# Attention order with the exponentials ahead of ScalarE's copies, and head mixing with queries and keys projected first

## The chip, the cores and the metric

The kernel runs on the 8 NeuronCores of one Trainium2 chip, as one launch. The batch of 16 images is split: each core takes two and computes their whole network alone; nothing passes between cores. The time is device microseconds of the slowest core. A core has five engines with a queue each, and each queue runs in program order: TensorE (PE; its weight loads are listed as PEld), VectorE (DVE), ScalarE (ACT), GpSimd (POOL) and SyncE (SP), which here issues nearly all DMAs. The engines meet only through semaphores that the program counts by hand.

## What is computed

Each image gives 16 image tokens and 128 text tokens of 192 numbers, 144 tokens in all. The reference then runs, each with a layer norm before and a residual add behind it:

1. layer 0: causal attention with 12 heads of 16;
2. layer 1: attention with 12 heads, whose queries, keys and values get a routed low-rank addition (two experts of eight, by a softmax gate);
3. a layer that attends over the 12 heads of each token, not over tokens ("head mixing" below), with two softmaxes whose results are combined with the factors 1 and lambda;
4. a feed-forward layer with one shared and eight routed experts.

```
qkv = x @ W_attn.T
q1, q2 = (q[:, :, :, 0], q[:, :, :, 1])          # two halves of a head's 16 coordinates
k1, k2 = (k[:, :, :, 0], k[:, :, :, 1])
s = einsum('bnqd,bnkd->bnqk', q, k) / sqrt(8);  a = softmax(s)
y = (o1 - lam_full * o2) * (1.0 - LAMBDA_INIT)
```

## The kernel before, in words

**Attention, both layers.** The two images of a core are called b = 0 and 1. PSUM has eight banks, four for each image: image b owns banks 4b to 4b + 3. Queries 0 to 127 of an image are handled by three groups of four heads (`scores_a`, L1132, g = 0, 1, 2), and the last 16 queries of all heads by one block, the tail (`scores_b`, L1148). For each group TensorE writes scores into two banks, VectorE takes the negative row maxima (`maxima_a`, L741), ScalarE takes exponentials with the row sums (`exp_a`, L444: four instructions and four reads of the sum), TensorE transposes the four heads' probabilities (`transposes_a`, L1157), and VectorE (`transposed_a`, L752) or ScalarE (`transposed`, L461) copies them out of PSUM. The copies of groups (0, 0), (1, 0) and (0, 2) are VectorE's, the others ScalarE's. For the tail there are `maxima_b`, `exp_b`, then `normalise_tail` (L763: reciprocal L766, scaling L768, a product with the head mask L772), `transposes_b` on TensorE (L1167) and `transposed_b` on VectorE (L776). `factors` (L757) and `transposes_x` (L1184) turn the reciprocal sums of the other queries; `values` (L1193) multiplies with the values; `output`, the output projection (L1284) and the residual follow. The values are projected by `values_in` (L1116) into the banks named by `VALUE_BANKS` and copied out by `values_out` on VectorE (L728).

**What sets the order.** Each engine's list is written out by hand: TensorE's in L1209 to L1286, VectorE's in L800 to L853, ScalarE's in L471 to L500. A bank is used several times within a layer, so a writer waits for the readers of the use before. Three such waits matter here: `scores_a(l, 1, 0)` and `scores_a(l, 1, 1)` wait for `v_ready`, as banks 4 to 7 hold the projected values until `values_out`; the third group of an image waits for that image's second group of exponentials (L1134); and `transposes_a(l, b, 1)` writes the bank from which the copy of group 0 reads:

```
if g == 1:
    pe.wait_ge(pt_dve[b], 2 * l + 1 if b == 0 else l + 1)      # L1160
```

`pt_dve[1]` is raised by `transposed_a(l, 1, 0)` alone. `keep_clock` (L980) puts matmuls on constant data between the others, and nobody reads what they write.

**Head mixing.** The 288 tokens of a core are three tiles of 96. For each tile TensorE projects queries and keys (384 columns) into one bank and values (192 columns) into another (L1291); ScalarE copies them to SBUF in a head-innermost layout (L504, L508 to L510) and scales the queries; VectorE multiplies all pairs of heads, half of the 16 coordinates at a time (`mix_pairs`, product in L293); TensorE sums the products over the coordinates (`sum_scores`, L1299) except that VectorE halves those of tile 1 first; VectorE and ScalarE do the softmaxes (`mix_softmax_in`, L863, to `mix_softmax_out`, L871); VectorE multiplies with the values (L311), TensorE sums (`sum_values`, L1307) and projects (`mix_project`, L1314).

**Beside it** GpSimd splits expert weights into two parts (L371 to L396), at any time and without PSUM; SyncE issues the next expert's weights when a buffer comes free.

Of the kernel before, what the change touches and what calls it, by code (L numbers as in the profile page):

```python
# [29 lines left out]
HD = D // H  # L30
# [41 lines left out]
MEAN_BANKS = [7, 2]  # L72
VALUE_BANKS = [4, 6]
SPREAD_BANK = [6, 6, 3]
# [7 lines left out]
def program(nc, a, out):  # L82
    ctx = ExitStack()
    with ctx:
# [87 lines left out]
        def part(n_rows, first, pattern=None, **sizes):  # L172
# [63 lines left out]
        down_lora, disp_ready, disp_done, disp_sb, ad_ready, adrep_ready = (  # L236
            sem(n) for n in ("down_lora", "disp_ready", "disp_done", "disp_sb", "ad_ready", "adrep_ready"))
        mix_proj, mix_qk, mix_copied, prod_dve, score_sum = (
            sem(n) for n in ("mix_proj", "mix_qk", "mix_copied", "prod_dve", "score_sum"))
# [20 lines left out]
        def bank(b, n):  # L260
            return 4 * b + n
# [147 lines left out]
        def _(act):  # L409
# [61 lines left out]
            for l in range(2):  # L471
# [21 lines left out]
                exp_b(l, 0)  # L493
                transposed(l, 0, 1)
                exp_a(l, 1, 2)
                exp_b(l, 1)
                transposed(l, 1, 1)
                transposed(l, 1, 2)
# [5 lines left out]
            for i in range(NT):  # L504
                act.wait_ge(mix_proj, i + 1)
                qk_in = ps[0:TR, 2 * i, 0:2 * D].rearrange("p (n a r) -> p n r a", n=2, a=H)
                qk_out = qkvt[:, i, 0:2, :].rearrange("p n (r a) -> p n r a", a=H)
                nc.scalar.mul(qk_out[:, 0], qk_in[:, 0], QSCALE[2])  # L508
                copy(qk_out[:, 1], qk_in[:, 1]).then_inc(mix_qk, 1)
                copy(qkvt[:, i, 2, :], ps[0:TR, 2 * i + 1, 0:D]).then_inc(mix_copied, 1)  # L510

            def mix_exponents(i):
                act.wait_ge(mix_sub, i + 1)
                fn(mix[:, i], mix[:, i], ACT.Exp).then_inc(mix_exp, 1)

# [59 lines left out]
        def _(dve):  # L575
# [105 lines left out]
            dve.wait_ge(qt_copied, 1)  # L681
            for b in range(G):
                queries_b(b)
            nc.vector.memset(coef[:, 0:H], 1.0 - LAMBDA_INIT)
# [115 lines left out]
            for l in range(2):  # L800
# [17 lines left out]
                if l == 1:  # L818
                    for b in range(G):
# [4 lines left out]
                        if b == 0:  # L824
                            dve.wait_ge(q_done, 3)
                            ts(q[:, 1], ps[0:R, 1, 0:N], QSCALE[l], None, ALU.mult).then_inc(q1_ready, 1)
                maxima_a(l, 0, 0)
                values_out(l, 0)
                maxima_a(l, 0, 1)
                values_out(l, 1)  # L830
                if l == 1:
                    dve.wait_ge(q_ready, 2)
                    dve.wait_ge(q1_ready, 1)
                    for b in range(G):
                        queries_b(b)
                maxima_a(l, 1, 0)
                maxima_a(l, 1, 1)
                transposed_a(l, 0, 0)
                maxima_a(l, 0, 2)
                maxima_b(l, 0)  # L840
                transposed_a(l, 1, 0)
                maxima_a(l, 1, 2)
                maxima_b(l, 1)
                normalise_tail(l, 0)
                transposed_a(l, 0, 2)
                transposed_b(l, 0)
# [12 lines left out]
            def mix_pairs(i, half):  # L859
                dve.wait_ge(mix_qk, i + 1)  # L860
                head_pairs(tt, i, half).then_inc(prod_dve, 1)
# [115 lines left out]
        def _(pe):  # L977
# [189 lines left out]
            def transposes_b(l, b):  # L1167
                pe.wait_ge(pb_ready[b], l + 1)
                pe.wait_ge(pt_act[b], l + 1 if b == 0 else 2 * l + 1)
                dst = ps[:, bank(b, TAIL_T), :]  # L1170
# [13 lines left out]
            def transposes_x(l, b):  # L1184

                pe.wait_ge(inv_ready[b], l + 1)
                dst = ps[:, bank(b, SPREAD_T), :]
                for c in range(C):
                    ins = tr(dst[0:R, c * 128:(c + 1) * 128],
                             inv_x[:, b, c * HC:(c + 1) * HC, :].rearrange("p h r -> p (h r)"), ident)  # L1190
                ins.then_inc(tx_done[b], 1)

            def values(l, b, c):  # L1193

                pe.wait_ge(pt_dve[b] if b == 0 else pt_act[b], 2 * l + 2)
                pe.wait_ge(ptb_ready[b], l + 1)
                dst = ps[0:R, bank(b, VALUES), c * T:(c + 1) * T]
# [11 lines left out]
            for l in range(2):  # L1209
# [33 lines left out]
                scores_a(l, 0, 0)  # L1243
                values_in(l, 0, slice(l, 2))
                pe.wait_ge(k_ready, 2 * l + 1)
                scores_a(l, 0, 1)
                values_in(l, 1)
                pe.wait_ge(v_ready, G * l + 1)
                if l == 1:
                    pe.wait_ge(kbd_ready, 3)  # L1250
                scores_a(l, 1, 0)
                pe.wait_ge(v_ready, G * l + 2)
                scores_a(l, 1, 1)
                transposes_a(l, 0, 0)
                scores_a(l, 0, 2)
                scores_b(l, 0)
                transposes_a(l, 0, 1)
                transposes_a(l, 1, 0)
                scores_a(l, 1, 2)
                scores_b(l, 1)  # L1260
                transposes_a(l, 1, 1)
                transposes_a(l, 0, 2)
                keep_clock(3, bank(0, VALUES))
# [27 lines left out]
            for i in range(NT):  # L1291
                for c in range(C):
                    pe.wait_ge(y_ready, 2 * 2 + c + 1)
                    for bk, cols in ((2 * i, slice(0, 2 * D)), (2 * i + 1, slice(2 * D, 3 * D))):
                        ins = mm(ps[0:TR, bk, 0:cols.stop - cols.start], y[0:R, c, i * TR:(i + 1) * TR],
                                 w_qkv[2][0:R, c, cols], start=c == 0, stop=c == C - 1)
                ins.then_inc(mix_proj, 1)

# [14 lines left out]

            def mix_project(i):  # L1314

                cols = slice(i * TR, (i + 1) * TR)
                for c in range(C):
                    pe.wait_ge(mix_out, C * i + c + 1)
                    for bk, first, last in ((6, 0, DA), (7, DA, DA + 2 * DB)):
                        ins = mm(ps[:, bk, cols], w_mix[:, c, first:last], o[:, c, cols], start=False,  # L1320
                                 stop=i == NT - 1 and c == C - 1)
                        if i == NT - 1 and c == C - 1:
                            ins.then_inc(proj_done, 1)

            for i in range(NT):
                if i == 1:
                    pe.wait_ge(halves_done, 1)
                    sum_scores(1, slice(0, 2 * H * H), HD // 4).then_inc(score_sum, 1)
                    continue
                for half in range(2):  # L1330
                    pe.wait_ge(prod_dve, 2 * i + half + 1)
                    ins = sum_scores(i, slice(half * H * H, (half + 1) * H * H))
# [7 lines left out]
            sum_values(1, 0)  # L1340
            mix_project(0)
            pe.wait_ge(av_dve, C + 2)
            sum_values(1, 1)
            keep_clock(2, 5)
            pe.wait_ge(halves_done, 2)
            sum_values(2, 0, H // 2)
            mix_project(1)
            pe.wait_ge(halves_done, 3)
            sum_values(2, 1, H // 2)
            mix_project(2)  # L1350

# [180 lines left out]
```

## Time and profile before

| | |
|---|---|
| median of 3 runs | 206.11 us (205.69 to 207.0) |
| the profiled execution's own time | 204.07 us |
| its span on the slowest core (core 3) | 202.2 us (200.4 to 202.2 over the cores) |
| PE busy | 188.3 us (93% of the span) |
| DVE busy | 142.8 us (71%) |
| ACT busy | 73.5 us (36%) |
| POOL busy | 44.6 us (22%) |

The span is the time from the first to the last instruction of that core; the execution's own time has some 2 us outside it. All times of the trace are microseconds from the start of the span. PE's busy share contains the fillers of `keep_clock` (28.4 us) and overlaps of pipelined matmuls, so it isn't the share in which TensorE is needed. Layer 0's attention lies at 28.6 to 53.4 us, layer 1's at 69 to 94.7 (its norm and routing before that), head mixing at 101 to 132.5, the experts from 144.7 on.

### The profile page before, as it was taken

The numbers are of one execution on the slowest core, as the hardware profiler recorded it, in microseconds if no ns is written. First come the engines' busy times: TensorE is split into PE (matmuls) and PEld (weight loads), VectorE is DVE, ScalarE is ACT, GpSimd is POOL, SyncE is SP. The second block draws the span as 40 slices with busy tenths as digits, with TensorE's granted clock in tenths as the row PEclk, the third lists the DMA queues.
The fourth block names the chain that finished last, engine by engine and source line by source line (L and its number), as shares of the span: only waits on it lengthen the run. The fifth ranks groups of instructions, "written<-read, shape, count | busy, mean of one in ns | idle before, by whom it ended". The sixth has DMA issues, their size and how long they took to land.

```text
span 202.2 us, 3782 instructions; the slowest of 8 cores (200.4 to 202.2 us)
## 1 busy us (share of the span) xinstructions
PE 188.3 (93%) x1416; PEld 149.4 (74%) x1416; DVE 142.8 (71%) x369; ACT 73.5 (36%) x242; POOL 44.6 (22%) x95
## 2 busy tenths in 40 slices
PE   7785999999999999899999998999999999999992
PEld 2362666866757675577669898866899999999991
DVE  0856577796556658874549999726868996998573
ACT  2110316961004266920121011021626745673330
POOL 4000039999700699900000000000000000000000
PEclk9999999999999999999999999999999999999999
DMA  6899999263500087170000000000000268000001
GB/s 148 208 315 250 288 259 237 56 168 110 108 0 0 2 213 174 43 191 26 0 3 0 0 3 0 0 0 3 0 2 5 74 144 211 2 0 0 3 0 44
DMA packets 7591, 16.64 MB, mean 82 GB/s; under 512 B 1524, under 2 KB 2740, under 8 KB 7574
## 3 DMA queue, kind: packets, MB, share of 16 engines
q1 hardware_dynamic: 7158, 16.22, 31.5%
q8 instruction: 11, 0.18, 0.4%
q10 hardware_dynamic: 416, 0.20, 0.3%
q14 instruction: 6, 0.05, 0.1%
HBM read 16.19 MB, written 0.22 MB: 81 GB/s over the span
## 4 chain that ended last, share of the span: by engine, by line
PE 61%; DVE 24%; DMA 7%; ACT 3%; SPq 2%; issue 2%; DVEq 0%
DMA work<-in_wtok 7%; PE ps L983 6%; DVE work L293 4%; PE ps L1387 3%; DVE work L311 3%; PE ps L1391 3%; PE ps L1390 3%; PE ps L1389 3%; PE ps L1388 3%; PE ps L1141 3%; PE ps L1125 2%; PE ps L1204 2%; PE ps L1037 2%; PE ps L1284 2%; PE ps L1107 2%; PE ps L1402 2%
## 5 line engine op out<-in xcount | busy, mean ns | idle before, releaser
L983 PE MATMUL ps<-filler 128*128 128x512 bf16 x102 | 28.4, 398 | 1.8 <-POOL ones_d L359 1.3
L450 ACT ACTIVATE work<-ps,nmax 128x128 f32<-128x128 f32 (+1 forms) x48 | 18.4, 531 | 8.6 <-DVE nmax L743 8.6
L543 ACT ACTIVATE work<-ps 128x288 f32<-128x288 f32 x27 | 11.0, 412 | 24.4 <-PE ps L1391 24.3
L983 PEld LDWEIGHTS ps<-filler 128*128 128x128 bf16 x102 | 9.9, 104 | 11.7 <-issue 2.9
L1387 PE MATMUL ps<-y_hi,wa_hi 128*128 128x288 f32 x54 | 16.6, 307 | 0.3 <-DVE work L926 0.3
L924 DVE TENSOR_TENSOR work<-work,ps 128x288 f32<-128x288 f32 x24 | 10.9, 452 | 8.1 <-ACT work L543 7.1
L1391 PE MATMUL ps<-y_lo,wb 128*128 128x288 f32 x54 | 15.9, 295 | 0.0
L1390 PE MATMUL ps<-y_hi,wb 128*128 128x288 f32 x54 | 15.9, 295 | 0.0
L1388 PE MATMUL ps<-y_lo,wa_hi 128*128 128x288 f32 x54 | 15.9, 294 | 0.0
L1389 PE MATMUL ps<-y_hi,wa_lo 128*128 128x288 f32 x54 | 15.9, 294 | 0.0
L382 POOL TENSOR_TENSOR wb<-raw_b,wb 64x192 fp32r<-64x192 f32 x20 | 11.3, 596 | 13.3 <-DVE adrep L815 13.0
L926 DVE TENSOR_TENSOR work<-work,ps 128x288 f32<-128x288 f32 x27 | 12.2, 453 | 1.1 <-DVE work L924 0.2
L1310 PE MATMUL ps<-const,work 96*96 96x96 f32 x120 | 11.2, 250 | 1.2 <-DVE work L311 0.8
L930 DVE TENSOR_TENSOR hid_lo<-work,hid_hi 128x288 fp32r<-128x288 f32 x27 | 12.2, 452 | 0.1
L1310 PEld LDWEIGHTS ps<-const,work 96*96 96x96 f32 x120 | 10.7, 165 | 2.1 <-DVE work L311 1.0
L450 ACT ACTIVATION_READ_ACCUMULATOR work<-ps,nmax 128x1 f32 x48 | 11.9, 249 | 0.0
L549 ACT CAST hid_hi<-work 128x288 fp32r<-128x288 f32 x27 | 11.5, 426 | 1.1 <-DVE work L926 1.1
L371 POOL TENSOR_TENSOR wa_lo<-raw_a,wa_hi 128x192 fp32r<-128x192 f32 x20 | 11.3, 598 | 0.5 <-POOL wb L382 0.2
L1387 PEld LDWEIGHTS ps<-y_hi,wa_hi 128*128 128x128 f32 x54 | 10.1, 187 | 0.6 <-DVE work L926 0.6
L1388 PEld LDWEIGHTS ps<-y_lo,wa_hi 128*128 128x128 f32 x54 | 10.2, 188 | 0.0
L1389 PEld LDWEIGHTS ps<-y_hi,wa_lo 128*128 128x128 f32 x54 | 10.2, 188 | 0.0
L1390 PEld LDWEIGHTS ps<-y_hi,wb 128*128 128x128 f32 x54 | 10.1, 188 | 0.0
(269 smaller groups left out, 447.4 us busy)
## 6 DMA issues: line engine op xcount, KB each, us to landing
raw_a<-in_wgu_a SPq DMA_DIRECT2D x9, 384.0 KB, 3.8
raw_b<-in_wgu_b SPq DMA_DIRECT2D x9, 384.0 KB, 5.3
work<-in_wtok SPq DMA_DIRECT2D x5, 576.0 KB, 10.6
raw_d<-in_wdn SPq DMA_DIRECT2D x9, 288.0 KB, 6.2
w_qkv<-in_w_qkv SPq DMA_DIRECT2D x3, 432.0 KB, 13.5
work<-in_tok_x SPq DMA_DIRECT2D x1, 480.0 KB, 3.8
w_out<-in_w_out SPq DMA_DIRECT2D x2, 144.0 KB, 12.0
lora_b<-in_lora_b SPq DMA_DIRECT2D x1, 288.0 KB
```

Of the source, the lines that this page charges most:

```text
L371: tt(wa_lo[:, s, n, f], raw_a[:, r, n, f], wa_hi[:, s, n, f].bitcast(F32), ALU.subtract)
L450: ins = fn(pa[:, b, hh // HC, 0:KEYS[l], hh % HC], src, ACT.Exp, bias=nmax[:, b, hh:hh + 1], accum_out=total[:, b, hh:hh + 1])
L549: copy(hid_hi[:, j % 4], u_hid[:, j % 4]).then_inc(hidhi_ready, 1)
L926: tt(u_hid[:, i], (t_hid if e else s_hid)[:, i], ps[:, up_bank, 0:N], ALU.mult).then_inc(up_used, 1)
L930: tt(hid_lo[:, j % 4], u_hid[:, j % 4], hid_hi[:, j % 4].bitcast(F32), ALU.subtract)\
L983: mm(ps[:, bk, :], full(filler), filler[:, :].unsqueeze(1).to_broadcast([128, 4, 128]), start=True, stop=True)
L1310: ins = mm(ps[0:R, 2 * i + c, 0:TR], prod[i][:, b * D + c * R:b * D + (c + 1) * R], ident[0:TR, 0:TR], start=b == 0, stop=b == terms - 1)
L1387: mm(dst, wa_hi[:, s, n, cols], y_hi[:, 0], start=True, stop=False)
L1388: mm(dst, wa_hi[:, s, n, cols], y_lo[:, 0], start=False, stop=False)
L1389: mm(dst, wa_lo[:, s, n, cols], y_hi[:, 0], start=False, stop=False)
L1390: mm(dst, wb[:, s, n, cols], y_hi[:, 1], start=False, stop=False)
L1391: mm(dst, wb[:, s, n, cols], y_lo[:, 1], start=False, stop=True).then_inc(done, 1)
```

## The change

In attention, all three engines get another order, the same in both layers. On TensorE the value projection of the second image moves from ahead of its scores to behind all scores; that of the first image is cut in two parts around `scores_a(l, 0, 1)` (in layer 1 its first part stands ahead of all scores, as before); the transposes of groups (0, 1), (1, 0) and (0, 2) move behind all scores, and a wait for the second `values_out` stands ahead of those of group (1, 0). The two value banks are exchanged, so that the first image's values lie in bank 6 and the second's in bank 4. On VectorE `values_out(l, 1)` moves behind all maxima, `queries_b(1)` behind the second image's first two maxima, and `transposed_a(l, 1, 0)` behind `normalise_tail(l, 0)`. On ScalarE `transposed(l, 0, 1)` moves behind the last exponentials; the wait for it moves from `transposes_b` to `transposes_x`, and to `values`.

In head mixing each tile's queries and keys are projected ahead of its values, with a semaphore each; ScalarE copies queries and keys together, one half of the coordinates at a time, and VectorE's products of a half wait for that half alone. The scaling of the queries moves into the exponential. `mix_project` is split into its two chunks, which are placed one by one between the sums; the last two fillers go.

```diff
-VALUE_BANKS = [4, 6]
+VALUE_BANKS = [6, 4]
...
                 exp_a(l, 0, 2)
                 exp_b(l, 0)
-                transposed(l, 0, 1)
                 exp_a(l, 1, 2)
                 exp_b(l, 1)
+                transposed(l, 0, 1)
                 transposed(l, 1, 1)
...
-                nc.scalar.mul(qk_out[:, 0], qk_in[:, 0], QSCALE[2])
-                copy(qk_out[:, 1], qk_in[:, 1]).then_inc(mix_qk, 1)
+                for half in range(2):
+                    r = slice(half * HD // 2, (half + 1) * HD // 2)
+                    copy(qk_out[:, :, r], qk_in[:, :, r]).then_inc(mix_qk, 1)
+                act.wait_ge(mix_v, i + 1)
                 copy(qkvt[:, i, 2, :], ps[0:TR, 2 * i + 1, 0:D]).then_inc(mix_copied, 1)
...
-                fn(mix[:, i], mix[:, i], ACT.Exp).then_inc(mix_exp, 1)
+                fn(mix[:, i], mix[:, i], ACT.Exp, scale=QSCALE[2]).then_inc(mix_exp, 1)
...
-            for b in range(G):
-                queries_b(b)
+            queries_b(0)
...
                 maxima_a(l, 0, 0)
+                maxima_a(l, 0, 1)
                 values_out(l, 0)
-                maxima_a(l, 0, 1)
-                values_out(l, 1)
+                maxima_a(l, 1, 0)
+                maxima_a(l, 1, 1)
                 if l == 1:
                     dve.wait_ge(q_ready, 2)
                     dve.wait_ge(q1_ready, 1)
-                    for b in range(G):
-                        queries_b(b)
-                maxima_a(l, 1, 0)
-                maxima_a(l, 1, 1)
+                    queries_b(0)
+                queries_b(1)
                 transposed_a(l, 0, 0)
                 maxima_a(l, 0, 2)
                 maxima_b(l, 0)
-                transposed_a(l, 1, 0)
                 maxima_a(l, 1, 2)
                 maxima_b(l, 1)
+                values_out(l, 1)
                 normalise_tail(l, 0)
+                transposed_a(l, 1, 0)
                 transposed_a(l, 0, 2)
                 transposed_b(l, 0)
...
-                dve.wait_ge(mix_qk, i + 1)
+                dve.wait_ge(mix_qk, 2 * i + half + 1)
...
             def transposes_b(l, b):
                 pe.wait_ge(pb_ready[b], l + 1)
-                pe.wait_ge(pt_act[b], l + 1 if b == 0 else 2 * l + 1)
...
             def transposes_x(l, b):
                 pe.wait_ge(inv_ready[b], l + 1)
+                pe.wait_ge(pt_act[b], l + 1 if b == 0 else 2 * l + 1)
...
                 pe.wait_ge(pt_dve[b] if b == 0 else pt_act[b], 2 * l + 2)
+                if b == 0:
+                    pe.wait_ge(pt_act[0], l + 1)
...
                 scores_a(l, 0, 0)
-                values_in(l, 0, slice(l, 2))
+                if l == 0:
+                    pe.wait_ge(yrep_ready, 1)
+                    values_in(l, 0, slice(0, 1))
                 pe.wait_ge(k_ready, 2 * l + 1)
                 scores_a(l, 0, 1)
-                values_in(l, 1)
-                pe.wait_ge(v_ready, G * l + 1)
+                values_in(l, 0, slice(1, 2))
                 if l == 1:
                     pe.wait_ge(kbd_ready, 3)
                 scores_a(l, 1, 0)
-                pe.wait_ge(v_ready, G * l + 2)
+                pe.wait_ge(v_ready, G * l + 1)
                 scores_a(l, 1, 1)
                 transposes_a(l, 0, 0)
                 scores_a(l, 0, 2)
                 scores_b(l, 0)
-                transposes_a(l, 0, 1)
-                transposes_a(l, 1, 0)
                 scores_a(l, 1, 2)
                 scores_b(l, 1)
+                values_in(l, 1)
+                transposes_a(l, 0, 1)
+                pe.wait_ge(v_ready, G * l + 2)
+                transposes_a(l, 1, 0)
+                transposes_a(l, 0, 2)
                 transposes_a(l, 1, 1)
-                transposes_a(l, 0, 2)
                 keep_clock(3, bank(0, VALUES))
                 transposes_b(l, 0)
...
-                for c in range(C):
-                    pe.wait_ge(y_ready, 2 * 2 + c + 1)
-                    for bk, cols in ((2 * i, slice(0, 2 * D)), (2 * i + 1, slice(2 * D, 3 * D))):
+                for bk, cols, done in ((2 * i, slice(0, 2 * D), mix_proj), (2 * i + 1, slice(2 * D, 3 * D), mix_v)):
+                    for c in range(C):
+                        pe.wait_ge(y_ready, 2 * 2 + c + 1)
...
-                ins.then_inc(mix_proj, 1)
+                    ins.then_inc(done, 1)
...
+                pe.wait_ge(mix_qk, 2 * i + 2)
                 for half in range(2):
                     pe.wait_ge(prod_dve, 2 * i + half + 1)
...
             sum_values(1, 0)
-            mix_project(0)
+            mix_project(0, 0)
+            mix_project(0, 1)
             pe.wait_ge(av_dve, C + 2)
             sum_values(1, 1)
-            keep_clock(2, 5)
+            mix_project(1, 0)
+            mix_project(1, 1)
             pe.wait_ge(halves_done, 2)
             sum_values(2, 0, H // 2)
-            mix_project(1)
+            mix_project(2, 0)
             pe.wait_ge(halves_done, 3)
             sum_values(2, 1, H // 2)
-            mix_project(2)
+            mix_project(2, 1)
```

## Rows read from the trace of the kernel before

**Rows 1.** The chain that ended last: start us, length us, engine, tile, line.
```profile
43.84 0.36 DVE work L779
...
47.43 0.51 PE ps L1180 x4
...
86.30 0.36 DVE work L779
...
87.23 0.69 PE ps L1204 x12
...
103.95 5.17 DVE work L293 x4
```
**Rows 2.** Timeline, TensorE, layer 0: start us, length us, instruction; idle before it.
```profile
29.81 0.82 PE L1125 MATMUL ps<-w_qkv,y 97*128 97x192 f32 x4
...
31.21 0.70 PE L1141 MATMUL ps<-work,q 32*128 32x256 f32 x4
...
38.64 0.70 PE L1141 MATMUL ps<-work,q 32*128 32x256 f32 x4
...
40.14 1.29 PE L1163 MATMUL ps<-const,work 128*128 128x128 f32 x8
41.27 0.81 PE L983 MATMUL ps<-filler 128*128 128x512 bf16 x3
42.21 0.39 PE L1172 MATMUL ps<-const,pb 96*128 96x96 f32 x2
...
43.29 0.51 PE L1180 MATMUL ps<-const,work 96*96 96x16 f32 x4 [0.26 <-DVE work L772]
```
**Rows 3.** Timeline, VectorE, layer 0.
```profile
31.37 0.41 DVE L733 COPY va<-ps 128x96 f32<-128x96 f32 x2
...
34.54 0.69 DVE L743 TENSOR_REDUCE nmax<-ps 128x4 f32<-128x512 f32 x1 [0.21 <-PE ps L1144]
...
38.75 0.69 DVE L754 COPY work<-ps 128x512 f32<-128x512 f32 x1 [0.67 <-PE ps L1163]
...
40.72 0.15 DVE L766 RECIPROCAL inv_b<-total_b 96x2 f32<-96x2 f32 x1
...
43.16 0.68 DVE L754 COPY work<-ps 128x512 f32<-128x512 f32 x1
```
**Rows 4.** Timeline, ScalarE, layer 0: the first exponentials of two groups that follow each other.
```profile
36.65 0.50 ACT L450 ACTIVATE work<-ps,nmax 128x128 f32<-128x128 f32 x1
...
38.02 0.54 ACT L450 ACTIVATE work<-ps,nmax 128x128 f32<-128x128 f32 x1
```
**Rows 5.** Timeline, layer 1.
```profile
73.13 0.92 PE L1125 MATMUL ps<-w_qkv,y 97*128 97x192 f32 x4
...
75.50 0.76 PE L1141 MATMUL ps<-work,q 32*128 32x288 f32 x4
...
81.27 0.75 PE L1141 MATMUL ps<-work,q 32*128 32x288 f32 x4
...
82.40 0.76 PEld L1163 LDWEIGHTS ps<-const,work 128*128 128x128 f32 x5
...
83.11 0.15 DVE L766 RECIPROCAL inv_b<-total_b 96x2 f32<-96x2 f32 x1
```
**Rows 6.** Timeline, head mixing.
```profile
101.24 5.98 PE L1295 MATMUL ps<-w_qkv,y 96*96 96x384 f32 x24
...
103.38 0.33 ACT L508 ACTIVATE work<-ps 96x192 f32<-96x192 f32 x1 [6.12 <-PE ps L1295]
...
107.06 9.94 PE L1302 MATMUL ps<-work,const 96*96 96x144 f32 x72
...
111.69 0.45 DVE L867 TENSOR_REDUCE work<-ps 96x24 f32<-96x288 f32 x1
```
**Rows 7.** Timeline, TensorE, head mixing: the longest idle time from 20 us on.
```profile
122.31 2.28 PE L1310 MATMUL ps<-const,work 96*96 96x96 f32 x24 [0.79 <-DVE work L311]
```
**Rows 8.** Groups by line, TensorE, first 4.2 us: busy us, mean ns | idle before.
```profile
L983 PE MATMUL ps<-filler 128*128 128x512 bf16 x7 | 3.2, 630 | 1.3 <-POOL ones_d L359 1.3
```

More of the change, by code:

```diff
@@ L237, in program @@
             sem(n) for n in ("down_lora", "disp_ready", "disp_done", "disp_sb", "ad_ready", "adrep_ready"))
+        mix_v = sem("mix_v")
         mix_proj, mix_qk, mix_copied, prod_dve, score_sum = (
@@ L1312, in sum_values, with mix_project @@
                 ins.then_inc(av_sum, 1)
-            def mix_project(i):
+            def mix_project(i, c):
                 cols = slice(i * TR, (i + 1) * TR)
[L1317 to L1323, printed above, removed]
+                pe.wait_ge(mix_out, C * i + c + 1)
+                for bk, first, last in ((6, 0, DA), (7, DA, DA + 2 * DB)):
+                    ins = mm(ps[:, bk, cols], w_mix[:, c, first:last], o[:, c, cols], start=False,
+                             stop=i == NT - 1 and c == C - 1)
+                    if i == NT - 1 and c == C - 1:
+                        ins.then_inc(proj_done, 1)
             for i in range(NT):
```

## The prediction

> **What bounds the kernel now.** I read the chain of waits in order of time first, then the timeline of each engine in the three stretches that the change touches. The last part of either attention layer is a relay of VectorE and TensorE. In layer 0 VectorE works through both tails without a break up to 47.4, where TensorE takes over with the second image's tail product at 47.43 [rows 1] and is the bound to the layer's end. In layer 1 the hand-over is one step earlier: VectorE's copies of the first image's tail begin at 86.30, and the value products wait for them until 87.23 [rows 1]; from there TensorE is the bound. Head mixing is VectorE's: the chain holds the pairwise products from 103.95 [rows 1] and stays on VectorE up to the last halving, some 24 us. So in attention the question is when `normalise_tail(0)` starts and how long after it `transposed_b(0)` can start; in mixing, when the first product starts.
>
> **Layer 0, the part ahead of the tail.** One whole value projection leaves the front of TensorE's order: eight instructions from 29.81 to 31.21, 1.40 us [rows 2]. The second image's first scores come that much earlier, and with them its first maxima: 34.54 - 1.40 = 33.14, done at 33.83 (0.69) [rows 3]. VectorE is free for it, since `queries_b(1)` has moved behind the maxima and the first image's value copies (two pairs of 0.41 [rows 3]) are over by 33.0. ScalarE then runs the two groups of the second image back to back, 1.37 each (36.65 to 38.02 [rows 4]): 33.9 + 2.74 = 36.6. TensorE's wait for them ahead of `scores_a(1, 2)` ends at about 36.7; before, those scores began at 38.64 [rows 2]. This is the gain that the new order makes: 1.9 us. Now it is spent. Scores and tail scores last 1.50 (38.64 to 40.14 [rows 2]): 38.2. `values_in(1)` follows, 1.40: 39.6, 39.7 with the drain. VectorE waits for it with `values_out(1)`, which stands ahead of `normalise_tail(0)`: 0.8 more, 40.55. Before, the normalisation started at 40.72: **-0.15**. What ScalarE moves (its copy `transposed(0, 1)` behind all exponentials, 0.6) lies in the open: its result is now wanted only by `transposes_x(0)`, after 47. `queries_b(1)`, moved into the gap ahead of `maxima_a(0, 2)`, delays that image's last exponentials, which by the same count end near 39.5, a microsecond ahead of their use at 40.55; without this cover it would cost its own 0.8 to 1.2.
>
> **Layer 0, the tail.** Before, `transposed_a(1, 0)` stood in a 0.67 us gap of VectorE at 38.75 [rows 3]; now it comes after `normalise_tail(0)`. TensorE's `transposes_a(1, 1)` overwrites the bank which that copy reads and waits for it, and behind this wait, in order, stand three fillers and `transposes_b(0)`, for which VectorE then waits in `transposed_b(0)`. Before: normalisation 2.44 (40.72 to 43.16), `transposed_a(0, 2)` 0.68, then `transposed_b(0)` at once at 43.84 [rows 1, 3]. After: normalisation 2.44, `transposed_a(1, 0)` 0.68, so the same 3.12, and then a round trip, worked out from rows 2: 0.1 to start (an estimate from the gaps of 0.03 to 0.1 between a releaser's end and a start in these rows), four transposes 0.6 (half of eight, 40.14 to 41.27), three fillers 0.64 (0.81 less the drain), the two transposes 0.14, two fillers 0.43, the two products 0.51, 0.05 to VectorE: **+2.5**. `transposed_a(0, 2)` fits inside it and is free. All that follows on VectorE up to the hand-over at 47.43 is in a row, and TensorE's stretch behind it keeps its length. Layer 0: 2.5 - 0.15 = **+2.35**. TensorE stands still for some 1.8 us, from the end of `transposes_a(0, 2)` near 41.9 to 43.7.
>
> **Layer 1.** Here the projection that leaves the front is 2.06 us: 73.13 to 75.50 less the 0.31 of the filler and start-up that stay [rows 5]. `scores_a(1, 0)` goes from 75.50 to 73.44; its maxima, which stood behind `values_out(1)` and all tail queries, end near 75.0. Two groups of exponentials at 1.4 (rows 4, with a little for 144 columns): 77.85. `scores_a(1, 2)` starts at 78.3 with its filler, against 81.27 [rows 5]: 3 us gained. Scores and tail scores 1.13 (81.27 to 82.40 [rows 5]), `values_in(1)` 2.06 and its drain 0.2, `values_out(1)` 0.8: the normalisation starts at 82.45 against 83.11 [rows 5], **-0.65**. The same hold follows; no fillers stand in the middle of `transposes_b` here, but one more pair of transposes does (0.2): 0.1 + 0.6 + 0.64 + 0.14 + 0.2 + 0.51 + 0.05, about **+2.3**. `transposed_b(0)` goes from 86.30 to some 87.95, and the value products from 87.23 with it. Layer 1: **+1.65**.
>
> **Mixing.** A tile's projections take 1.94 (a third of 5.98 less the drain [rows 6]), a third of it values (192 of 576 columns). With queries and keys first, ScalarE's copy starts 0.65 earlier than 103.38 [rows 6]. VectorE waited for two copies (103.38 to 103.95 [rows 1, 6]); now it waits for the first half alone, 0.33 and 0.04: 0.2 more. The products could start 0.85 earlier. But the first softmax needs the sums of the first tile, and TensorE reaches these no sooner: the projections still fill it to 107.06, and the sums are 72 instructions in 9.94 [rows 6], in the code 64 of 144 columns and 8 of 288, so 80 units of 0.124; the first 32 end at 111.03, 111.2 with the drain. VectorE took them at 111.69 [rows 6]. So **-0.5** is what gets through. The value copy waits for a semaphore of its own now; behind it on ScalarE stand the next tile's copies, not wanted before 105.6, and the values are there at 103.35 as before. Scaling inside the exponential costs nothing, as the instruction is the same. At the end `mix_project` comes in single chunks, and two fillers go; both the last halving and TensorE's list move by the same 0.5, so I take nothing more. No DMA is moved, and the queue of SyncE sees only later semaphores of GpSimd, in whose work nothing changes place.
>
> **Sum.** 2.35 + 1.65 - 0.5 = **+3.5 us**. The profiled execution took 204.07 (span 202.2, the rest outside it) and would take 207.6; it lies 1% below the median of the runs, 206.11, on which I put the sum: **209.6**. Bounds: the leads ahead of the tails -0.6 to +0.3 and -1.2 to 0 (an exponential group more or less of cover), the round trips 2.2 to 2.7 and 2.1 to 2.6, mixing -0.9 (all of 0.85 goes through) to 0. Ends together: +1.6 to +5.6, that is 207.7 to 211.7. A VectorE instruction on GpSimd's busy time runs slow in both kernels at the same places, which I hold at nothing.
>
> **A rule against it.** From 20 us on TensorE's longest hole is 0.79 us, ahead of 122.31, and 24 matmuls behind it take 2.28 [rows 7], the pace of the rest; the sum takes this for the new holes of 1.8 us too. The first seven fillers of the kernel took 3.2 us, 0.46 each against 0.22 for those at 41.27 [rows 2, 8]: the lower level of the clock, 1.2 GHz, after standing idle, and seven at that level cost 1.5 us. The Trainium skill ("TensorE: Matmul & The Clock Gate", Part 1) says that the chip throttles a TensorE that has been idle and lets it up only after activity; by that rule the longer holes could bring the low level back.
>
> **The rivals.**
> A (forecast, 0.80): the hold binds in both layers, 209.6.
> B, not slower (0.06): `transposes_a(1, 1)` does not hold TensorE, so `transposed_b(0)` follows VectorE's own list. Place: that one wait; it decides at 41.9 in layer 0, when TensorE gets there, and `transposed_a(1, 0)` would have to be over; I have it ending at 43.7. Then only its own 0.68 is added per layer: 0.53 + 0.03 - 0.5 = 0, 206.1. For it: the wait cost nothing at 38.75 [rows 3]. Against: 2.44 us of normalisation now stand ahead of the copy.
> C (0.06): the lead is larger, and normalisation starts when the first image's tail exponentials end (39.5 and, by the same count, 80.7): -1.2 + 2.5 and -2.4 + 2.3, with mixing +0.7: 206.8. For it: these are ready by then. Against: `values_out(1)` stands in front and waits for TensorE.
> D (0.06): the clock falls in each hole, 1.5 us twice: 212.6. Against: the fillers and transposes around each hole.
> The rest (0.02) is a gain that I don't see.
>
> **How the numbers follow.** The measurement can tell about 1% (2.06 us) from no change. A lies above that but for its lowest end; B and C lie within it. Slower by over 1%: 0.85; within: 0.13; faster: 0.02. The range goes by A's bounds, 207.6 to 211.8; it leaves out B, C and D, 0.18 in all.
>
> **What would show it.** In the new profile TensorE's first transposes of the second image's second group wait for VectorE's copy of line 754 in both layers, some 1.8 us idle, and `transposed_b(0)` starts some 5.6 us after the reciprocal of line 766 in layer 0, against 3.12. `scores_a(1, 2)` starts near 36.8. The first product of mixing starts 0.85 sooner after the projections' start, and VectorE waits about 0.35 us for the first sums. Wrong would be: that wait absent (B), the reciprocal right behind the tail exponentials (C), or fillers of 0.4 us behind the hole (D).

## The result

The changed kernel takes 209.56 us (median of 4 runs, 209.24 to 209.84) against 206.29 for the kernel before beside it: ratio 1.0175, interval 1.0134 to 1.0216. That is +3.3 us; the forecast was +3.5, 209.6. Ratios here and below leave out executions that were disturbed by a lowered clock, most of them over much of the span, as both kernels have it, some only by short falls of the kind described below, so that a ratio can understate what these cost.

The total agrees, but three of the things that make it up do not have their forecast sizes. Start with the cores of the profiled execution (span, mean granted TensorE clock):

```profile
core 0: 208.0 us, clock 0.983
...
core 3: 204.0 us, clock 0.996
core 4: 204.5 us, clock 0.987
...
core 6: 206.5 us, clock 0.983
```

They spread by 4 us, where those of the kernel before lay within 1.8 (200.4 to 202.2). To take the cores apart I read the same five moments from each core's timeline and count from its first scores. Of the kernel before, the core of the rows stands here; in layer 0 and in mixing all its cores agree within 0.06, in layer 1 they take 22.55 to 23.42 (mean 23.09).

| us | before, core 3 | after, core 3 | core 0 | core 6 |
|---|---|---|---|---|
| first scores at | 28.95 | 28.31 | 31.04 | 27.57 |
| layer 0: scores to `transposed_b(0)` | 14.89 | 17.32 | 18.14 | 18.90 |
| layer 0: scores to first residual | 23.59 | 25.45 | 26.57 | 26.94 |
| layer 1: scores to first residual | 23.41 | 24.49 | 24.61 | 26.19 |
| mixing: projections to the output copy | 31.23 | 30.74 | 30.74 | 30.74 |

Core 3 shows the change without a fall of the clock; cores 0 and 6 have something on top. TensorE on core 3, layer 0 (start us, length us, instruction; idle before it):

```profile
40.16 1.34 PE L1165 MATMUL ps<-const,work 128*128 128x128 f32 x8 [0.32 <-DVE vb L738]
43.29 0.78 PE L1165 MATMUL ps<-const,work 128*128 128x128 f32 x4 [1.79 <-DVE work L756]
43.91 0.81 PE L985 MATMUL ps<-filler 128*128 128x512 bf16 x3
...
44.73 0.59 PE L985 MATMUL ps<-filler 128*128 128x512 bf16 x2
...
46.23 0.75 PE L1208 MATMUL ps<-work,va 128*32 128x128 f32 x24
```

The second line, the first four of the second image's second group of transposes, is the hold: 1.79 us of standing still for VectorE's copy (line 756, line 754 before). In [rows 2] these transposes ran on without it. In layer 1 the hold is there too, but shorter:

```profile
86.45 0.78 PE L1165 MATMUL ps<-const,work 128*128 128x128 f32 x4 [1.20 <-DVE work L756]
```

VectorE in layer 0 on the same core, with the wait for the round trip in its first line:

```profile
45.63 0.36 DVE L781 COPY work<-ps 128x192 f32<-128x192 f32 x1 [1.89 <-PE ps L1181]
...
46.25 0.43 DVE L763 COPY work<-inv 128x192 f32<-128x192 f32 x1
...
46.79 0.98 DVE L770 TENSOR_SCALAR pb<-pb,inv_b 96x144 f32<-96x144 f32 x2
47.92 0.80 DVE L774 TENSOR_TENSOR work<-pb,const 96x96 f32<-96x96 f32 x2
```

The same list in the kernel before, which follows line 779 of [rows 1] there, was longer:

```profile
44.46 0.59 DVE L761 COPY work<-inv 128x192 f32<-128x192 f32 x1
...
45.15 1.08 DVE L768 TENSOR_SCALAR pb<-pb,inv_b 96x144 f32<-96x144 f32 x2
46.38 0.99 DVE L772 TENSOR_TENSOR work<-pb,const 96x96 f32<-96x96 f32 x2
```

Now core 0, behind the same hole:

```profile
46.03 0.78 PE L1165 MATMUL ps<-const,work 128*128 128x128 f32 x4 [1.79 <-DVE work L756]
...
47.57 1.06 PE L985 MATMUL ps<-filler 128*128 128x512 bf16 x2
...
50.00 1.09 PE L1208 MATMUL ps<-work,va 128*32 128x128 f32 x24
```

Two fillers take 1.06 instead of 0.59. The table by stretch shows the clock beside it (stretch, length, busy us of PE, PEld, DVE, ACT and POOL, PEclk, DMA share, GB/s; core 0, then core 3):

```profile
44.00:48.00 4.00, 2.21 (x13) 1.44 (x13) 2.34 (x5) 0.59 (x1) 3.92 (x9) 0.92 0.15 54
48.00:52.00 4.00, 4.00 (x41) 3.18 (x40) 2.61 (x10) 0.93 (x2) 3.83 (x9) 0.66 0.38 104
...
44.00:48.00 4.00, 3.97 (x48) 2.93 (x47) 2.15 (x8) 1.54 (x3) 3.75 (x8) 1.00 0.14 15
48.00:52.00 4.00, 3.97 (x76) 3.13 (x78) 2.07 (x7) 0.37 (x1) 3.92 (x9) 1.00 0.80 254
```

On core 0 the granted clock fell to the lower level (0.5, 1.2 GHz) for part of it. Behind layer 0's hole this happened on cores 0, 1, 2, 6 and 7, behind layer 1's on 5 and 6; on 3 and 4 nowhere in attention. Between 24 us and the last few of the span, no core of the kernel before had such a stretch. One costs 1.0 to 1.7 us: 26.50 to 26.94 against 25.45 in layer 0, 26.2 against 24.5 in layer 1. In mixing, against [rows 6], on core 0:

```profile
107.51 5.98 PE L1302 MATMUL ps<-w_qkv,y 96*96 96x384 f32 x24
109.00 0.53 ACT L511 COPY work<-ps 96x192 f32<-96x192 f32 x2 [5.47 <-PE ps L1302]
109.35 5.16 DVE L294 TENSOR_TENSOR work<-work 96x1152 f32<-96x1152 f32 x4 [1.82 <-ACT work L511]
...
117.45 0.45 DVE L869 TENSOR_REDUCE work<-ps 96x24 f32<-96x288 f32 x1 [0.29 <-PE ps L1309]
```

The first product comes 1.84 after the projections (2.71 before), the first softmax 9.94 after them (10.45 before), behind a wait for TensorE's sums.

### The profile page after: what moved, and what is told of

It is laid out like the page before. It is cut to its first block, busy times and chain, and to the rows that moved or that the text cites. A ratio compares the mean times of both kernels' runs of the same rounds, so it can differ in the third digit from the quotient of the medians.

```text
span 208.0 us, 3781 instructions; the slowest of 8 cores (204.0 to 208.0 us)
## 1 busy us (share of the span) xinstructions
PE 191.5 (92%) x1414; PEld 151.9 (73%) x1414; DVE 141.5 (68%) x369; ACT 74.2 (36%) x242; POOL 44.7 (22%) x95
## 4 chain that ended last, share of the span: by engine, by line
PE 68%; DVE 13%; DMA 8%; ACT 5%; SPq 2%; issue 1%; DVEq 0%
DMA work<-in_wtok 8%; PE ps L985 7%; ACT work L451 4%; PE ps L1396 3%; PE ps L1400 3%; PE ps L1399 3%; PE ps L1398 3%; PE ps L1317 3%; PE ps L1397 3%; PE ps L1302 3%; PE ps L1208 3%; PE ps L1039 2%; PE ps L1143 2%; PE ps L1291 2%; PE ps L1127 2%; DVE work L312 2%
## 5 line engine op out<-in xcount | busy, mean ns | idle before, releaser
L985 PE MATMUL ps<-filler 128*128 128x512 bf16 x100 | 30.0, 424 | 2.2 <-POOL ones_d L360 1.3
L985 PEld LDWEIGHTS ps<-filler 128*128 128x128 bf16 x100 | 10.4, 110 | 14.0 <-issue 5.8
L1165 PE MATMUL ps<-const,work 128*128 128x128 f32 x48 | 9.0, 319 | 3.8 <-DVE work L756 3.1
L451 ACT ACTIVATION_READ_ACCUMULATOR work<-ps,nmax 128x1 f32 x48 | 11.2, 233 | 0.0
L1165 PEld LDWEIGHTS ps<-const,work 128*128 128x128 f32 x48 | 7.6, 234 | 4.9 <-issue 3.4
L745 DVE TENSOR_REDUCE nmax<-ps 128x4 f32<-128x512 f32 (+1 forms) x12 | 8.7, 722 | 3.6 <-PE ps L1146 2.1
```

The source lines that it names most:

```text
L451: ins = fn(pa[:, b, hh // HC, 0:KEYS[l], hh % HC], src, ACT.Exp, bias=nmax[:, b, hh:hh + 1], accum_out=total[:, b, hh:hh + 1])
L985: mm(ps[:, bk, :], full(filler), filler[:, :].unsqueeze(1).to_broadcast([128, 4, 128]), start=True, stop=True)
L1165: ins = tr(ps[:, bank(b, TRANSPOSE_BANK[g]), j * 128:(j + 1) * 128], pa[:, b, hh // HC, 0:128, hh % HC], ident)
```

## Experiments

**The hold taken away** (`no_hold`), TensorE's list:

```
-                transposes_a(l, 1, 1)
                 keep_clock(3, bank(0, VALUES))
                 transposes_b(l, 0)
+                transposes_a(l, 1, 1)
```

> The changed kernel with one edit: on TensorE transposes_a(l, 1, 1) goes behind transposes_b(l, 0). Theory 1 (that wait holds TensorE, and through it VectorE's transposed_b): the time from the reciprocal of line 766 to the first copy of transposed_b falls from 5.6 us (layer 0) and 4.8 (layer 1) to VectorE's own list, about 3.8 and 3.3; TensorE has no idle time of 1.8 us there any more, so the granted clock goes back to 1.00 on all cores; the time falls by about 1.7 + 1.3 and what the clock cost, to 205.5 to 206.5, within 0.5% of the kernel before. Rival (the hold costs nothing that is not lost elsewhere, the late values_out(1) is what costs): the span between those two falls, but the residual of each layer comes no sooner, and the time stays at 209 or above.

Ratio 1.0037 (0.9988 to 1.0086). On core 3 TensorE goes on through fillers and tail without the hole, and VectorE's `transposed_b(0)` follows its own copies:

```profile
41.54 0.81 PE L985 MATMUL ps<-filler 128*128 128x512 bf16 x3
...
42.68 1.27 DVE L756 COPY work<-ps 128x512 f32<-128x512 f32 x2
...
43.88 0.34 DVE L781 COPY work<-ps 128x192 f32<-128x192 f32 x1
```

Layer 0's residual comes 23.63 to 23.70 us after the first scores on all eight cores, 1.8 us sooner than on core 3 of after, with no clock fall; layer 1's after 22.7 to 23.1 on six cores (22.55 to 23.42 before). On the other two the clock fell near 80 us, ahead of the tail, behind a smaller hole (0.67 us, where TensorE waits for the second image's exponentials): 24.28. Since the rest of the order is after's, this one wait is what made attention longer.

**The hole filled** (`fill_hole`): the wait stays, eight fillers (layer 0) or five (layer 1) stand in its place.

```
                 transposes_a(l, 0, 2)
+                keep_clock(8 if l == 0 else 5, bank(0, VALUES))
                 transposes_a(l, 1, 1)
```

> The changed kernel with more fillers on TensorE ahead of the waiting transposes_a(l, 1, 1): eight in layer 0 and five in layer 1, 0.22 us each, which is the length of the idle time. The order of everything else stays. Theory 2 (besides the hold, the clock falls in the idle time on some cores, which costs those 0.8 to 1.6 us): granted clock 1.00 in the stretch on all cores, every core's layer 0 takes 25.4 to 25.6 us from its first scores to its first residual (cores 3, 4, 5 of the changed kernel) instead of up to 26.9, and the time falls by 0.5 to 1.5 us, to 208.1 to 209.0. Rival (the clock is not what differs between the cores): the spread between cores stays, and the time is the same or, through the fillers, up to 0.3 us longer.

Ratio 1.0174 (1.0103 to 1.0244), no gain over after's, where I had expected 0.5 to 1.5 us. By stage the filled hole shows: layer 0 takes 25.44 to 25.52 on all eight cores, core 3's value. Two cores still lost 1.5 us in layer 1, ahead of the filled hole.

**All the places filled** (`after_held`): the fillers above, three more (`keep_clock(3, 4)`, layer 1) ahead of `scores_a(l, 1, 2)`, and the end of mixing as before.

> The kernel after with the clock held and nothing else changed in what is computed or in the order of the steps: eight fillers (layer 0) and five (layer 1) in the holes ahead of the second image's second group of transposes, three in layer 1's 0.67 us hole ahead of its last scores, and the end of mixing as in the kernel before. Theory 1 (after's loss is the two holds, +1.86 and +1.2 us, less 0.49 in mixing, and what it lost beyond that was the clock): stages of 25.45, 24.5 and 30.75 us on all cores, +2.6 us, ratio 1.011 to 1.014. Rival (the forecast's sum was right as it stood, +3.5 us with the clock held): ratio 1.016 to 1.019.

Ratio 1.0154 (1.0096 to 1.0212). Stages on all eight cores: 25.44 to 25.50, 24.48 to 24.51, 30.73 to 30.75. In place of the hole:

```profile
42.75 1.89 PE L985 MATMUL ps<-filler 128*128 128x512 bf16 x8
44.71 0.78 PE L1165 MATMUL ps<-const,work 128*128 128x128 f32 x4
```

With the clock held the three stages differ from core 3 of before by +1.9, +1.1 and -0.5, so +2.5. Against the mean of before's eight cores layer 1 differs by +1.4, and from the first scores to the end a core of this run takes 175.75 us against 173.0: +2.8. The interval of the ratio holds both theories; it is the stages that decide for the first.

**Attention alone and mixing alone.** The two halves of the change, each put on the kernel before.

> The attention part of the change alone, mixing as in the kernel before. Theory 1 (the holds cost 1.86 and 1.2 us with the clock held, and the long hole lets the granted clock fall on some cores for about 1.5 us more): 25.45 and 24.5 us for the two stages where the clock is held, up to 27 and 26 where it falls, 31.24 for mixing, no fall near 131 us; +3.1 us on undisturbed cores and +4 to +5 on the others, ratio 1.016 to 1.022. Rival (the slowest core, by its start, is mostly one whose clock holds): 1.013 to 1.016.

Ratio 1.0256 (1.0192 to 1.032), above both expectations. Layer 0 took 25.46 on two cores and 26.55 to 26.96 on six; layer 1 24.5 to 24.75 on four and 26.0 on four. The stage values are the expected ones; more cores fell than in after's profile, and three in both layers.

> The kernel before with the head mixing part of the change alone. Theory (the first softmax is bound by TensorE's sums, which start no sooner): the first product starts 0.87 us earlier, the first softmax 0.50 earlier, and the stage 0.5 us shorter; 205.8 us, 0.25% faster. Rival (all of the earlier start goes through): 205.4. Rival (later stages or a wait eat it): 206.3.

Ratio 1.0061 (1.0011 to 1.011), where I had expected a gain. The stage is 30.73 to 30.75 on every core, as expected; the loss is behind it, on cores 0 and 5 of the profile. Cores 5 and 3, TensorE, where the output copy is done:

```profile
130.25 0.69 PE L1322 MATMUL ps<-o,w_mix 96*128 96x96 f32 x4 [0.33 <-ACT o L522]
131.21 1.32 PE L1359 MATMUL ps<-work,ones_d 128*128 128x288 f32 x2 [0.27 <-ACT work L533]
...
131.21 0.69 PE L1322 MATMUL ps<-o,w_mix 96*128 96x96 f32 x4 [0.33 <-ACT o L522]
132.16 0.75 PE L1359 MATMUL ps<-work,ones_d 128*128 128x288 f32 x2 [0.27 <-ACT work L533]
```

The same work in the same order, and on core 5 at half pace from there (PE busy, PEclk, DMA share, GB/s):

```profile
120.00:131.00 11.00, 10.00 (x100) 1.00 0.00 0
131.00:141.00 10.00, 9.79 (x29) 0.51 0.01 2
```

From the copy to the end cores 0 and 5 took 74.4 and 74.5 us, the others 69.7.

**Which part of mixing does that.** `mix_front` keeps of the mixing change only its front (projections, copies, scale); `mix_filled` has all of it and one filler in each of the three gaps of some 0.3 us at its end:

```
             sum_values(2, 0, H // 2)
+            keep_clock(1, 3)
             mix_project(2, 0)
             pe.wait_ge(halves_done, 3)
             sum_values(2, 1, H // 2)
+            keep_clock(1, 3)
             mix_project(2, 1)
+            keep_clock(1, 3)
```

> The kernel before with only the front of the mixing change (queries and keys projected first, copied by coordinate half, the value copy behind its own wait, the scale inside the exponential); the end of mixing stays as before, with whole-tile output products and the two fillers. The run with the whole mixing change had its stage 0.49 us shorter on all cores and was still no faster, as the granted clock fell to 0.5 for 10.24 us on two of eight cores from 131 us on, which cost 4.7 us there. Theory 1 (it is the end part, single chunks without the two fillers, that lets the clock fall): no core falls near 131 us, the stage is 30.75 or a little more, the ratio is 0.996 to 0.999. Theory 2 (the front part does it, or the earlier phase): the fall is still seen on one core in eight or so, and the ratio is 1.003 to 1.008.

> The kernel before with the whole mixing change, and one filler in each of the three gaps of some 0.3 us that TensorE has at the end of mixing (ahead of the last two output products and behind them). Theory 1 (the gaps at the end let the clock fall): no fall near 131 us, stage 30.75, ratio 0.996 to 0.999. Theory 2 (something ahead of them): the falls stay, ratio 1.003 to 1.008.

Ratios 0.9945 (0.9911 to 0.9979) and 0.9947 (0.9906 to 0.9988), the stage 30.73 to 30.75 in both, and in neither profile a core whose clock falls near 131 us. Over all the compared runs, a core's mean clock was 0.9765 or less, which such a fall makes, on 7 of 64 cores of `mix_only`, none of 72 of `mix_front` and one of 80 of `mix_filled`. So it is the end of mixing, where output products come in single chunks behind waits for ScalarE and two fillers are gone. Which of these two opens the gaps that matter is not separated; filling the gaps is enough. TensorE in `mix_front`, where the fillers and whole-tile products are back:

```profile
126.58 0.60 PE L986 MATMUL ps<-filler 128*128 128x512 bf16 x2
127.56 1.26 PE L1313 MATMUL ps<-const,work 96*96 96x96 f32 x12 [0.39 <-DVE work L304]
128.66 1.06 PE L1323 MATMUL ps<-o,w_mix 96*128 96x96 f32 x8
```

I read no such fall off the four runs of after itself (none of 32 cores): that it costs after anything is not shown.

Nor do falls need the new order of attention: in the profile of `mix_filled`, whose attention is that of before, the clock fell on cores 0 and 1 at 87 us, and layer 1 took 26.4 us there against 22.6 to 23.4 on the others.

**GpSimd held back.** In both kernels, layer 0:

```
             for e in range(SLOTS):
+                if e == 1:
+                    pool.wait_ge(inv_ready[1], 1)
```

> The kernel before, but GpSimd waits with its long work (from its second step on) until the second image's tail of layer 0 is normalised, so that VectorE's list in layer 0 has no GpSimd work beside it. Looked at in the stretch alone, not in the whole time. Theory 1 (VectorE's instructions there are stretched by GpSimd's work beside them): the first image's normalisation, from the reciprocal to the transposed copies, takes some 2.1 us instead of 3.12 (scaling 0.5 instead of 1.08 each pair), and from there to the first residual 8.0 instead of 8.7. Rival (the operands or the partition range set these durations): 3.12 and 8.7 stay.

> The kernel after, with GpSimd's long work held back in layer 0 as in the run of that kind with the kernel before (there 2.27 from the reciprocal to the transposed copies and 7.85 from there to the first residual, against 3.12 and 8.71). Looked at in that stretch alone. Theory 1 (the list behind the transposed copies was 0.57 shorter in the kernel after only because other work of GpSimd's stood beside it): 7.85 here too, as in the kernel before with GpSimd held back. Rival (the new order itself makes it shorter): under 7.6, so that the difference between the kernels stays.

From `transposed_b(0)` to the first residual both now take 7.85 us on every core, where they took 8.7 and 8.1. In after the normalisation ends sooner too, so that TensorE's hole in layer 0 is 0.52 us instead of 1.79; behind it the clock fell on none of eight cores. The list in the kernel before with GpSimd standing still:

```profile
44.61 0.26 DVE L763 COPY work<-inv 128x192 f32<-128x192 f32 x1
...
44.97 0.49 DVE L770 TENSOR_SCALAR pb<-pb,inv_b 96x144 f32<-96x144 f32 x2
45.61 0.42 DVE L774 TENSOR_TENSOR work<-pb,const 96x96 f32<-96x96 f32 x2
```

About half of what they were. From the reciprocal to `transposed_b(0)` the kernel before takes 2.27 (2.1 expected, 3.12 with GpSimd beside it): 0.42 of that is a wait for TensorE that had been hidden. Copies out of PSUM (0.68, line 756 here) did not change. The whole gained nothing (one run, 205.69 against 205.87): layer 0 is 1.7 us shorter, but GpSimd's work came down on the normalisation behind the layer, and from the residual to layer 1's first scores core 3 took 1.6 us more:

```profile
56.61 0.51 POOL L393 CAST wa_hi<-raw_a 128x384 fp32r<-128x384 f32 x1
...
56.72 0.41 DVE L593 TENSOR_TENSOR rt<-rs 96x3 f32<-96x3 f32 x1
57.06 0.51 POOL L394 CAST wb<-raw_b 128x384 fp32r<-128x384 f32 x1
57.16 0.42 DVE L594 TENSOR_TENSOR rt<-rt,var 96x3 f32<-96x3 f32 x1
```

Instructions of three elements a partition, 0.16 us elsewhere, each end within 0.02 us of the end of the cast beside them (57.13 and 57.12, 57.58 and 57.57).

**A better order.** The first image's tail goes ahead of the second image's value copies, and the held copy goes to ScalarE (`tail_first`; VectorE's list, then ScalarE's; TensorE's follows it: `transposes_b(l, 0)` ahead of `transposes_a(l, 1, 0)`, that ahead of the first value products, and `transposes_a(l, 1, 1)` behind them):

```
-                values_out(l, 1)
                 normalise_tail(l, 0)
-                transposed_a(l, 1, 0)
+                values_out(l, 1)
                 transposed_a(l, 0, 2)
...
                 transposed(l, 0, 1)
+                transposed(l, 1, 0)
```

> The changed kernel with VectorE's normalise_tail(l, 0) ahead of values_out(l, 1), the copy of group (1, 0) given from VectorE to ScalarE, and TensorE's transposes of the second image behind transposes_b(l, 0). If the cause is the order of these steps and not the moved projection or the late exponentials: normalise_tail(0) starts when the first image's tail exponentials end (10.5 us from the first scores in layer 0 against 11.7, 10.4 in layer 1 against 12.2), no idle time of TensorE above 0.8 us, layer 0 is 0.4 us and layer 1 about 1.6 us shorter than in the kernel before, mixing 0.5: 203.5 to 204.5, faster than both kernels. Rival (VectorE's longer list in the tail bounds the layer whatever its order): 206 or above.

> The kernel after with the first image's tail ahead of the second image's value copies and the copy of the second image's first group on ScalarE (as in the run before), and besides three fillers in layer 1's hole of 0.67 us ahead of the second image's last scores, and one filler in each of the three gaps at the end of mixing. Theory 1 (what was left of the gain there was eaten by the clock, which fell near 78 us on two of eight cores and near 131 us on others): no falls at either place, 202.5 to 203.5, ratio 0.985 to 0.990. Rival (the slowest core's start decides, not the clock): as without the fillers, ratio 0.994 to 0.998.

> The first image's tail ahead of the second image's value copies, that image's first group copied by ScalarE, three fillers in layer 1's 0.67 us hole, and the end of mixing as in the kernel before with the front of the mixing change kept. Stages 22.72, 22.35 and 30.75 us, 0.9 + 0.9 + 0.5 = 2.3 us under the kernel before: ratio 0.987 to 0.991. Rival (the slowest core's start hides it): 0.994 to 0.998.

The ratios are 0.9957 (0.9893 to 1.0021, three runs, so no gain is shown), 0.987 (0.9824 to 0.9916, from two runs only) and 0.9936 (0.9908 to 0.9963, ten runs). Layer 0 takes 22.7 us and layer 1 22.3 to 22.5 in all three, except for two cores of the first (24.0 in layer 1), whose clock fell near 78 us, and one of the second (30.7 in layer 0), whose clock was low from 19 to 56 us; with three fillers ahead of layer 1's last scores, in the other two, no core fell there. `tail_first_held` is faster than the kernel before, by 0.6%, and its ratio lies below after's. Its three stages are together 2.0 us shorter than on before's average core, and the median of its cores' spans is 2.2 shorter (199.15 against 201.4), but the slowest core gained 1.3, close to what the rival had: four of its profiled cores started their scores late, behind a low clock that began at 18 to 20 us, ahead of all that was changed. Whether that is chance stays open.

## Why the prediction was right, and where it was not

**The hold, right.** Rival B named the one wait, and `no_hold` removes it. On core 3 of after the reciprocal stands 5.60 us ahead of `transposed_b(0)` (5.6 forecast), TensorE's hole in layer 0 is 1.79 (1.8), the second image's last scores start 8.0 us after the first scores (7.85), and `transposed_b(0)` comes 2.43 later (2.35). The lead in layer 0 is 0.05 (0.15). In layer 1 the hole is 1.20, not 1.8. C is out: the normalisation waits for `values_out(1)`, as said. One reading was wrong without cost: `transposed(0, 1)` is wanted by the first value products too, at 46.23 and not after 47, but ScalarE ended it at 41.16. The five fillers that stand behind the hold are part of the round trip; no run takes them out, so what they cost is not shown.

**"A VectorE instruction on GpSimd's busy time runs slow in both kernels at the same places, which I hold at nothing": wrong**, in both layers. Behind `transposed_b(0)` of layer 0 the list is 0.57 us shorter in after, so that +2.43 becomes +1.86 at the residual. In layer 1 of core 3 the first scaling pair took 0.61 (1.26 before), so that the round trip is +1.6 and not +2.3, with the lead 0.54 (0.65): +1.1 where I had +1.65. The work that is moved in time meets another part of GpSimd's; `pool_late_before` and `pool_late_after` show that this is the whole difference in layer 0. In layer 1 no run holds GpSimd back, but the cores of before differ by themselves. The pair and GpSimd's four subtractions on core 3, before and then after:

```profile
83.30 1.26 DVE L768 TENSOR_SCALAR pb<-pb,inv_b 96x144 f32<-96x144 f32 x2
83.32 2.26 POOL L382 TENSOR_TENSOR wb<-raw_b,wb 64x192 fp32r<-64x192 f32 x4
...
83.97 0.61 DVE L770 TENSOR_SCALAR pb<-pb,inv_b 96x144 f32<-96x144 f32 x2
84.36 2.35 POOL L383 TENSOR_TENSOR wb<-raw_b,wb 64x192 fp32r<-64x192 f32 x4
```

On cores 2, 3 and 7 of before the four start with the pair, which takes 1.26 to 1.27; on cores 0 and 6 they start 0.5 us later, and it takes 0.7; on the other three 0.84 or 0.85. This fits the same cause, but is no experiment. The rows that I had priced layer 1 from were those of a core with the long pair: against before's average core the round trip is +2.0, the lead 0.5 and the layer +1.4 to +1.5. The Trainium skill ("SBUF — State Buffer", "Who interferes with whom") has a VectorE instruction with two SBUF inputs contend with a GpSimd instruction that reads SBUF, since the two engines share a port pair under an exclusive lock; the three-element instructions above, which end with the cast beside them to 0.02 us, agree with it.

**The clock, wrong in the sum.** I took the pace behind the 0.79 us hole of [rows 7] for the new holes too, and gave the falling clock (D) 0.06, at 1.5 us a hole. On five of eight cores it fell behind the 1.79 us hole and on two behind layer 1's of 1.20; the price, 1.0 to 1.7 us, was about right (seven fillers at 0.46 against 0.22 make 1.7, not the 1.5 that I gave). The sign that I had named, fillers of 0.4 us behind the hole, is there on core 0 (0.53), though not in the first three. The Trainium skill's rule ("TensorE: Matmul & The Clock Gate", Part 1), that an idle TensorE is throttled, fits those cores, but cores 3, 4 and 5 kept the clock behind the same hole in layer 0.

**Mixing, right:** -0.49 (-0.5), the first product 0.87 sooner (0.85), 0.29 us of waiting for the sums (0.35). The step "two fillers go; [...] so I take nothing more" was an unpriced risk: put on the kernel before, the same end costs a core 4.7 us now and then, though no execution of after shows it.

**The sum.** With the clock held it is +2.5 us against core 3 of before and +2.8 against its average core, not +3.5. From the first scores to the end, an average core of after takes 177.0 us and one of before 173.0: the clock makes +4.0 out of it. The slowest core's 3.3 lies between, since which core is slowest depends also on when its scores start (27.6 to 31.0). So two terms too large and one left out met near the forecast: the mechanism of the hold was understood, but that the change came within 0.2 us of the forecast is luck. Beside the profiled execution of before, 204.07 us, that of after is even 5.8 longer: 2.1 of it is core 0's late start.

## What to carry to other kernels

Before an engine's copy is moved behind other work, look for the engine that overwrites its source and count what is queued behind that wait; the price is the round trip, not the copy. Judge such a change by stage and on every core: the time of the slowest one mixes in starts and clock falls. A step moved in time also meets another part of its port neighbour's work, so price its rows both with and without that neighbour, and from several cores.

## What the runs showed of the hardware

- Equal rows do not have equal clocks: behind the same 1.79 us hole the granted clock fell to the lower level on five cores of eight; with three gaps of 0.3 us at the end of mixing it fell on two cores of eight in the profile and, by the mean clock, on 7 of the 64 compared. Cores 0 and 3 of after, one fallen and one not, have the same rows ahead of the hole.
- With a hole of 0.52 us in place of 1.79 (`pool_late_after`, where GpSimd's work lies elsewhere too) none of eight cores fell in layer 0, against five and six of eight. A short hole is still not safe: behind the one of 0.67 us in layer 1 two of eight cores fell in `no_hold`, in `fill_hole` and in `tail_first`.
- Fillers in a hole cost nothing in time and held the clock: layer 0 took 25.44 to 25.52 us on sixteen cores of sixteen, against 25.45 to 26.96 without.
- GpSimd's work beside it stretched VectorE's scaling from 0.25 to some 0.6 us an instruction and three-element instructions from 0.16 to 0.42.
